# A gated graph network on eight cores: second graph's rests in pairs, reset rests first, rows by two queues, a tail without GpSimd sums

## The chip, the cores and the metric

The kernel runs on all eight cores of one Trainium2 chip (four cores to a die). The batch of 16 graphs is split, two graphs to a core; no core talks to another. The time is the device time of an execution, in microseconds, which is that of the slowest core. Engines are named as in the profile: PE is TensorE, PEld its weight loads, DVE is VectorE, ACT is ScalarE, POOL is GpSimd, SP is SyncE; SPq is SP's queue of DMA issues.

## The reference

Three steps of a gated graph network on x (16 graphs, 512 nodes, 256 features), then a residual and a layer norm; all in float32. The two aggregation matrices of the original are the same adjacency here.

```python
def _L0_gnn_ref(x, in_mat, out_mat, w3_w, w3_b, u3_w, u3_b, w4_w, w4_b, w5_w, w5_b, u5_w, u5_b):
    h = x
    for _ in range(3):
        a_in = jnp.einsum('nm,bmd->bnd', in_mat, h)
        a_out = jnp.einsum('nm,bmd->bnd', out_mat, h)
        av = jnp.concatenate([a_in, a_out], axis=-1)
        z = jax.nn.sigmoid(_lin(av, w3_w, w3_b) + _lin(h, u3_w, u3_b))
        r = jax.nn.sigmoid(_lin(av, w4_w, w4_b) + _lin(h, u3_w, u3_b))
        hv = jnp.tanh(_lin(av, w5_w, w5_b) + _lin(r * h, u5_w, u5_b))
        h = (1.0 - z) * h + z * hv
    return h
x = _layernorm(x + _L0_gnn_ref(x, adj, adj, ...), axis=-1)
```

## The kernel before

**Units.** A core's work is six units in the order graph 0, graph 1, graph 0, ...: one step of one graph each (`LAST` is 5). A unit aggregates the graph's rows with the adjacency, and then TensorE does, in this order, the state products (u3), the reset gate (w4, added to the state products), the candidate's aggregated part (w5), the update gate (w3 less w4, added to the reset gate's sum) and the candidate's reset part (u5). ScalarE reads each sum through a sigmoid or tanh; VectorE multiplies. Units 0 to 2 aggregate with plain products, units 3 to 5 with seven block products of sums of rows and of adjacency quarters.

**Heads and rests.** A float32 operand is split into a head (a cast by ScalarE to the type TensorE takes, `..._head`) and a rest (what the cast lost, a subtraction by VectorE in `rest`, `..._rest`). Each product is three: head by head, head by rest, rest by head. So each operand passes ScalarE, then VectorE, before TensorE can finish with it: `a` for the aggregated rows, `ht` for the state, `rh` for reset gate times state, `hn` for rows of the state.

**From one unit's state to the next aggregation.** VectorE makes the new state in two halves of features (`times_z`, `plus_kept`) and transposes each half in blocks (`transpose_blocks`) into `v`. SP's queue stores both halves in a DRAM buffer (`bounce`), waits until both have landed (`blocks_stored`), and fetches them back as rows of nodes into `hn` with four DMAs (in `send`). `hn_sent` counts their landings. The rows are wanted two units later, as the graphs alternate, but the splits and sums of rows (`first_sums_of_nodes` and so on) are made in the unit after.

**Order.** Every engine runs an instruction list written out by hand, in program order, and waits on semaphores by count; nothing is reordered. DMA issues stand in the lists of the engines that issue them: before the change all are in SP's.

**What the change touches.** The second graph's aggregation in unit 1: its products with heads (`aggregate_second`) run while the inputs load, chunk by chunk of 128 nodes, and its products of rests by adjacency heads run in `finish_second`, ahead of unit 1's state products, since `x1_rests` makes the rests in unit 0 in the storage of `hn_rest`. Its sums (in `ps_x`) are split by `plain_heads(1)` on ScalarE and `plain_rests(1)` on VectorE in unit 1. In units 3 and 4 VectorE does `reset_rest` between and behind the sums of rows. The tail (unit 5) works in two halves of nodes, so that the first half's gates, candidate and statistics overlap with the second half's products; the sum of the first graph's output with x and its layer norm run beside it. GpSimd sums there: x plus state (`xh`, in unit 4), half of the first graph's output, the second half's `rh_rest`, z times h and xh less that (`kept`); it also computes the powers for the layer norms, which it keeps. TensorE turns the result back into rows by products with an identity (`turn`) and accumulates the kept part and v there.

Of the kernel before, what the change touches and what calls it, by code (L numbers as in the profile page):

```python
# [15 lines left out]
F32 = mybir.dt.float32  # L16
# [11 lines left out]
def gated_graph_resnorm(nc, G, N, D, rows, x_t, u3_t, w4_t, w3_t, w5_t, u5_t, biases, out):  # L28
# [21 lines left out]
    with ExitStack() as ctx:  # L50
# [122 lines left out]
        second_half_y_ready = sem("second_half_y_ready")  # L173
        first_half_y_ready = sem("first_half_y_ready")
# [9 lines left out]
        zh_ready = sem("zh_ready")  # L184
        last_kept_ready = sem("last_kept_ready")
# [21 lines left out]
        zh = hn_sums[:, :, :, :].rearrange("p (k s) c d -> p k (s c d)", k=K)  # L207
# [36 lines left out]
        x1_rest = hn_rest[:, 0:C, :, :].rearrange("p (k s) c d -> p k (s c d)", k=K)  # L244
# [53 lines left out]

        block = ctx.enter_context(nc.Block())

        @block.sync
        def _(sp):
# [36 lines left out]
            sp.wait_ge(out_ready, 1)  # L339
# [10 lines left out]
        def _(pool):  # L350
# [9 lines left out]
            for k in range(K):  # L360
                pool.wait_ge(h_ready, 2 * (LAST - G) + k + 1)
                nc.gpsimd.tensor_tensor(xh[:, k, :], xt[:, 1, k, :], ht[:, 1, k, :], ALU.add).then_inc(xh_ready, 1)  # L362


            pool.wait_ge(hn_sent, 16 * Q * LAST)
            chunks = slice(CH, C)
            nc.gpsimd.tensor_tensor(first_graph[:, chunks], first_graph[:, chunks], moved[:, chunks], ALU.add
                                    ).then_inc(second_half_y_ready, 1)


            for k in range(K):
                cols = half_cols(1)

                pool.wait_ge(rh_head_ready, 2 * LAST + K + k + 1)
                nc.gpsimd.tensor_tensor(rh_rest[:, k, cols], rh[:, k, cols], rh_head[:, k, cols].bitcast(F32), ALU.subtract
                                        ).then_inc(rh_rest_ready, 1)

# [15 lines left out]

            cols, h = half_cols(1), state(LAST)
            for k in range(K):

                pool.wait_ge(z_ready, 2 * LAST + K + k + 1)
                nc.gpsimd.tensor_tensor(zh[:, k, cols], z[:, k, cols], h[:, k, cols], ALU.mult).then_inc(zh_ready, 1)
            for k in range(K):

                pool.wait_ge(zh_ready, k + 1)
                pool.wait_ge(xh_ready, k + 1)
                nc.gpsimd.tensor_tensor(kept[:, k, cols], xh[:, k, cols], zh[:, k, cols], ALU.subtract
                                        ).then_inc(last_kept_ready, 1)
# [13 lines left out]
        def _(pe):  # L418
# [31 lines left out]
            def finish_second():  # L450

                pe.wait_ge(x1_rest_ready, C)
                for k in range(K):
                    for c in range(C):
                        last = aggregate(ps_x, k, x1_place(x1_rest, c)[:, k, :], adj_head, c, last=c == C - 1)
                    last.then_inc(agg_done, 1)
# [91 lines left out]
            def first_reset_gate():  # L548
# [6 lines left out]
                for o in range(K):  # L555
# [10 lines left out]
                    last.then_inc(r_done, 1)  # L566

# [67 lines left out]
            candidate(0, ps_v)  # L635
# [7 lines left out]
            for u in range(1, LAST):  # L643
                if u < G:
                    finish_second()
# [27 lines left out]
            candidate(LAST, ps_last[1], second, range(1, K * K))  # L673

# [9 lines left out]
            reset_candidate(LAST, ps_last[1], second, half=1)  # L684

# [19 lines left out]
        def _(act):  # L705
# [9 lines left out]
            def candidate(u, outputs=range(K)):  # L715
# [4 lines left out]
                for o in outputs:  # L720
# [3 lines left out]
                                         ).then_inc(v_ready, 1)  # L724

# [87 lines left out]
            def first_unit():  # L813
# [10 lines left out]
                reset_head(0, 1)  # L824
                for o in range(K):
# [3 lines left out]
                act.wait_ge(x1_rest_ready, C)  # L829
                first_state_head(1)  # L830
# [18 lines left out]
            def plain_gathers(u):  # L849
                plain_heads(u)  # L850
# [6 lines left out]
            def unit(u):  # L857
# [5 lines left out]
                for o in range(K):  # L863
                    reset_gate(u, o)
# [13 lines left out]
            def last_candidate(half):  # L878
                for o in range(K):
# [26 lines left out]
            for k in range(K):  # L906
                act.wait_ge(blocks_stored[k], 16 * LAST)
# [11 lines left out]

            act.wait_ge(offset_ready, 1)  # L920
            for c in range(C):
                normalised = rows_raw[:, c, 0:D]
                last = nc.scalar.activation(normalised, normalised, ACT.Identity, bias=offset[:, 0, c:c + 1],
                                            scale=rstd[:, 0, c:c + 1])
            last.then_inc(out_ready, 1)

            last_candidate(1)
# [468 lines left out]
```

## Time and profile before

| | us |
|---|---|
| median of 2 runs (133.72, 134.65) | 134.18 |
| profiled execution, its own time | 135.03 |
| its span, first to last instruction, slowest core (core 5) | 133.2 |
| spans of cores 0 to 7 | 132.3, 133.1, 131.8, 131.6, 130.0, 133.2, 130.8, 131.9 |
| busy on core 5: TensorE, VectorE, ScalarE, GpSimd | 124.1, 100.1, 75.4, 13.0 |

The profiled execution lasted 1.8 us longer than its longest span, since a span leaves out what precedes the first and follows the last instruction. Times in the rows below count from the start of a core's span. The start to start distance of two products is what TensorE pays for the first; its shown end is modelled. Lines such as L950 or L1107 are those of helpers that many steps share, so rows are read by their tiles.

### The profile page before, as it was taken

Reading aid. Unit: us, or ns where it says so; the run is one execution under the profiler, and the core shown is the slowest. Engines: PE = TensorE matmul, PEld = TensorE weight load, DVE = VectorE, ACT = ScalarE, POOL = GpSimd, SP = SyncE. Lnnn points to the kernel's source line nnn. Section 1 sums busy time; section 2 is a strip of 40 time slices with the busy share of each in tenths; the row PEclk is TensorE's granted clock in tenths of the full one; section 3 lists DMA queues with packets and bytes.
Section 4 is the critical chain, followed back from the end, with each engine's and each line's share of the span. In section 5 each row is a group of like instructions: output and inputs, shape, how many; then the busy total and the mean of one; then the engine's idle time right before and its main releaser. Section 6 shows DMA issues by size and latency. Waiting matters only on the chain.

```text
span 133.2 us, 1848 instructions; the slowest of 8 cores (130.0 to 133.2 us)
## 1 busy us (share of the span) xinstructions
PE 124.1 (93%) x646; PEld 104.6 (78%) x646; DVE 100.1 (75%) x202; ACT 75.4 (57%) x147; POOL 13.0 (10%) x21
## 2 busy tenths in 40 slices
PE   6979979999989999999999999999999999999760
PEld 6946746888858888888889888799788898999650
DVE  0436469997947789768999944999949998479871
ACT  4224155769625671576595454985366944447751
POOL 2000000000000000000000000017000000047950
PEclk9999999999999999999999999999999999999998
DMA  4989980000055002440000531002350005500044
GB/s 149 205 271 335 321 271 24 5 0 0 0 160 157 0 0 82 117 124 0 0 0 6 151 100 62 0 0 79 88 149 0 5 2 157 154 9 0 0 157 157
DMA packets 11112, 11.65 MB, mean 87 GB/s; under 512 B 864, under 2 KB 9184, under 8 KB 11104
## 3 DMA queue, kind: packets, MB, share of 16 engines
q1 hardware_dynamic: 11104, 11.54, 29.2%
q8 instruction: 5, 0.08, 0.3%
q14 instruction: 3, 0.02, 0.0%
HBM read 7.87 MB, written 3.67 MB: 87 GB/s over the span
## 4 chain that ended last, share of the span: by engine, by line
PE 66%; DMA 10%; DVE 9%; issue 4%; POOL 4%; ACT 2%; SPq 2%; POOLq 1%; DVEq 0%; ACTq 0%
DMA xt<-in_x_t 10%; PE ps_r L538 8%; PE ps_r L544 7%; PE ps_r L546 7%; PE ps_r L545 7%; PE ps_v L544 6%; PE ps_v L545 5%; PE ps_v L546 5%; PE ps_agg L420 4%; PE ps_agg L477 3%; PE ps_agg L479 3%; PE ps_agg L487 3%; PE ps_v L604 3%; PE ps_r L550 2%; DVE ht_rest L950 2%
## 5 line engine op out<-in xcount | busy, mean ns | idle before, releaser
L544 PE MATMUL ps_r<-a_head,w_head 128*128 128x512 f32 (+1 forms) x52 | 18.7, 360 | 0.6 <-DVE a_rest L950 0.6
L546 PE MATMUL ps_r<-a_head,w_rest 128*128 128x512 f32 (+1 forms) x52 | 18.5, 357 | 0.0
L545 PE MATMUL ps_r<-a_rest,w_head 128*128 128x512 f32 (+1 forms) x52 | 18.5, 357 | 0.0
L790 ACT ACTIVATE r<-ps_r,bias 128x512 f32<-128x512 f32 (+1 forms) x14 | 8.8, 628 | 12.2 <-PE ps_r L546 12.1
L1107 DVE TENSOR_TENSOR rh<-r,ht 128x512 f32<-128x512 f32 (+1 forms) x10 | 6.9, 696 | 7.2 <-ACT r L790 7.2
L544 PEld LDWEIGHTS ps_r<-a_head,w_head 128*128 128x128 f32 x52 | 9.8, 189 | 2.7 <-issue 1.0
L362 POOL TENSOR_TENSOR xt<-xt,ht 128x512 f32<-128x512 f32 x2 | 3.0, 1488 | 88.7 <-DVE ht L1130 88.7
L546 PEld LDWEIGHTS ps_r<-a_head,w_rest 128*128 128x128 f32 x52 | 9.8, 189 | 1.4
L545 PEld LDWEIGHTS ps_r<-a_rest,w_head 128*128 128x128 f32 x52 | 9.8, 189 | 1.3
L538 PE MATMUL ps_r<-ht_head,u_head 128*128 128x512 f32 x24 | 9.5, 397 | 0.7 <-ACT ht_head L756 0.7
L801 ACT ACTIVATE z<-ps_r,bias 128x512 f32<-128x512 f32 (+1 forms) x14 | 8.7, 625 | 1.8 <-PE ps_r L546 1.7
L538 PE MATMUL ps_r<-ht_rest,u_head 128*128 128x512 f32 x24 | 9.5, 395 | 0.2 <-DVE ht_rest L950 0.2
L477 PE MATMUL ps_agg<-adj_head,hn_head 128*128 128x256 f32 x36 | 9.4, 284 | 0.0
L538 PE MATMUL ps_r<-ht_head,u_rest 128*128 128x512 f32 x24 | 9.4, 392 | 0.0
L479 PE MATMUL ps_agg<-adj_rest,hn_head 128*128 128x256 f32 x36 | 9.4, 283 | 0.0
L544 PE MATMUL ps_v<-a_head,w_head 128*128 128x512 f32 (+1 forms) x24 | 8.9, 372 | 0.0
L546 PE MATMUL ps_v<-a_head,w_rest 128*128 128x512 f32 (+1 forms) x24 | 8.9, 372 | 0.0
L545 PE MATMUL ps_v<-a_rest,w_head 128*128 128x512 f32 (+1 forms) x24 | 8.9, 371 | 0.0
L796 ACT CAST rh_head<-rh 128x512 fp32r<-128x512 f32 (+1 forms) x14 | 7.6, 556 | 2.1 <-DVE rh L1107 2.1
L723 ACT ACTIVATE v<-ps_v,bias 128x512 f32<-128x512 f32 x10 | 6.9, 705 | 1.3 <-PE ps_v L604 0.9
L950 DVE TENSOR_TENSOR rh_rest<-rh,rh_head 128x512 fp32r<-128x512 f32 (+1 forms) x12 | 7.5, 642 | 0.1
L1130 DVE TENSOR_TENSOR ht<-v,kept 128x512 f32<-128x512 f32 x10 | 7.2, 721 | 0.1
(158 smaller groups left out, 321.8 us busy)
## 6 DMA issues: line engine op xcount, KB each, us to landing
bounce<-v SPq DMA_DIRECT2D x10, 256.0 KB, 2.6
hn<-bounce SPq DMA_DIRECT2D x20, 128.0 KB, 2.9
rows_raw<-in_rows SPq DMA_DIRECT2D x3, 512.0 KB, 9.2
w_raw<-in_w_t SPq DMA_DIRECT2D x3, 512.0 KB, 13.5
xt<-in_x_t SPq DMA_DIRECT2D x2, 512.0 KB, 13.6
u_raw<-in_u_t SPq DMA_DIRECT2D x2, 256.0 KB, 11.8
out<-rows_raw SPq DMA_DIRECT2D x1, 512.0 KB, 3.4
out<-hn SPq DMA_DIRECT2D x2, 256.0 KB, 2.1
```

Of the source, the lines that this page charges most:

```text
L477: nc.tensor.matmul(acc, hn_head[:, h, c, :], adj_head[:, a, c, :], start=c == 0 and not joins, stop=False, skip_group_check=joins)
L479: nc.tensor.matmul(acc, hn_head[:, h, c, :], adj_rest[:, a, c, :], start=False, stop=False, skip_group_check=joins)
L538: nc.tensor.matmul(ps_r[:, o, :], weights[:, k, o * P:(o + 1) * P], state_part[:, graph(u), k, :], start=n % 6 == 0, stop=n % 6 == 5)
L544: nc.tensor.matmul(out_, whole, head[:, k, nodes], start=first, stop=False, skip_group_check=joins)
L545: nc.tensor.matmul(out_, whole, rest[:, k, nodes], start=False, stop=False, skip_group_check=joins)
L546: return nc.tensor.matmul(out_, low, head[:, k, nodes], start=False, stop=last, skip_group_check=joins)
L723: nc.scalar.activation(v[:, o, :], ps_v[:, o, :], ACT.Tanh, bias=bias[:, 2, o:o + 1]).then_inc(v_ready, 1)
L790: nc.scalar.activation(r[:, o, nodes], ps_r[:, o, nodes], ACT.Sigmoid, bias=bias[:, 1, o:o + 1]).then_inc(r_ready, 1)
L796: nc.scalar.copy(rh_head[:, k, nodes], rh[:, k, nodes]).then_inc(rh_head_ready, 1)
L801: nc.scalar.activation(z[:, o, nodes], ps_r[:, o, nodes], ACT.Sigmoid, bias=bias[:, 0, o:o + 1]).then_inc(z_ready, 1)
L950: return nc.vector.tensor_tensor(out_, whole, head.bitcast(F32), ALU.subtract)
L1130: nc.vector.tensor_tensor(ht[:, graph(u - 1), o, :], v[:, o, :], kept[:, o, :], ALU.add).then_inc(h_ready, 1)
```

## The change

- SP fetches only half of the rows (two of four DMAs); ScalarE's list waits for the stored blocks itself and fetches the other half (`fetch_second_rows`): between the two reset gates in units 1 and 2, ahead of them in units 3 to 5.
- The second graph's rests are made in the chunk loop, in the storage of `rh_rest`; their products stand in pairs (`second_by_rests`) between the gates of unit 0. VectorE waits for the last pair (`agg_done`) before it writes unit 0's `rh_rest`. The split of unit 1's sums moves to the end of unit 0 on both engines, and graph 1's state head on ScalarE ahead of unit 0's update gate.
- Units 3 and 4 do `reset_rest` before the sums of rows, as unit 2 did.
- In the tail GpSimd's sums go. VectorE makes xh, both halves of the first graph's output and the second half's rests; it subtracts h from the candidate in both halves, and TensorE adds xh itself as it turns. The second half's candidate products stand ahead of the first half's transposes. ScalarE's four normalisations of the first graph stand one before and three after the second tanh of the second half, and one normalisation of the second graph moves to VectorE.

```diff
+        x1_rest = rh_rest
+        def fetch_rows(queue, blocks):
+            for j in blocks:
+                queue.dma_start(hn[E * j:E * (j + 1), :, :], bounce[:, j, :].rearrange("(q e) f -> e q f", q=Q)
+                                ).then_inc(hn_sent, 16)
...
-                for j in range(Q):
-                    sp.dma_start(hn[E * j:E * (j + 1), :, :], bounce[:, j, :].rearrange("(q e) f -> e q f", q=Q)
-                                 ).then_inc(hn_sent, 16)
+                fetch_rows(sp, range(0, Q // 2))
...
-            sp.wait_ge(out_ready, 1)
+            sp.wait_ge(out_ready, C)
...
-            def finish_second():
+            def second_by_rests(c):
+                pe.wait_ge(x1_rest_ready, c + 1)
+                for k in range(K):
+                    last = aggregate(ps_x, k, x1_place(x1_rest, c)[:, k, :], adj_head, c, last=c == C - 1)
+                    if c == C - 1:
+                        last.then_inc(agg_done, 1)
...
                     last.then_inc(r_done, 1)
+                    second_by_rests(o)
...
-            candidate(0, ps_v)
+            for o in range(K):
+                candidate(0, ps_v, pieces=range(K * o, K * o + K))
+                second_by_rests(K + o)
...
             candidate(LAST, ps_last[1], second, range(1, K * K))
+            reset_candidate(LAST, ps_last[1], second, half=1)
...
+            pe.wait_ge(xh_ready, K)
             for k in range(K):
-                pe.wait_ge(last_kept_ready, k + 1)
                 for c in range(CH, C):
-                    turn(c, k, kept, start=True, stop=False)
+                    turn(c, k, xh, start=True, stop=False)
...
+            def fetch_second_rows(u):
+                for k in range(K):
+                    act.wait_ge(blocks_stored[k], 16 * u)
+                fetch_rows(act, range(Q // 2, Q))
...
                 reset_head(0, 1)
+                act.wait_ge(x1_rest_ready, C)
+                first_state_head(1)
                 for o in range(K):
                     update_gate(0, o)
                     update_complement(o)
-                act.wait_ge(x1_rest_ready, C)
-                first_state_head(1)
+                plain_heads(1)
...
                     gathers(u)
-                for o in range(K):
-                    reset_gate(u, o)
+                    fetch_second_rows(u)
+                reset_gate(u, 0)
+                if u < PLAIN:
+                    fetch_second_rows(u)
+                reset_gate(u, 1)
...
+            last_candidate(1, range(1))
             act.wait_ge(offset_ready, 1)
+            normalise_first(range(1))
+            last_candidate(1, range(1, K))
+            normalise_first(range(1, C))
...
                 rest(plain(adj_rest, c), chunk_quarters(c), plain(adj_head, c)).then_inc(adj_rest_ready, 1)
+                dve.wait_ge(x1_head_ready, c + 1)
+                rest(x1_place(x1_rest, c), x1_chunk(c), x1_place(x1_head, c)).then_inc(x1_rest_ready, 1)
...
+                dve.wait_ge(agg_done, K * G)
                 for k in range(K):
                     reset_rest(0, k)
-                x1_rests()
+                first_state_rest(1)
                 for k in range(K):
                     keep(0, k)
-                first_state_rest(1)
+                plain_rests(1)
...
-                if u < PLAIN:
-                    for k in range(K):
-                        reset_rest(u, k)
+                for k in range(K):
+                    reset_rest(u, k)
...
+                for k in range(K):
+                    new_state_plus_x(k)
...
+                first_graph_y(0)
+                for k in range(K):
+                    reset_rest(u, k, half_cols(1), 1)
+                first_graph_y(1)
+                for half in range(HALVES):
+                    dve.wait_ge(first_y_ready, half + 1)
+                    measure_first(half)
...
+                for k in range(K):
+                    less_h(1, k)
+                    last_by_z(1, k)
                 for c in range(CH):
                     measure(c)
                 moments(0)
```

## Rows read from the trace of the kernel before

**Rows 1.** Core 5 by stretch: length, busy us (instructions) by engine, clock, DMA.

```profile
37.50:56.70 19.20, 19.07 (x84) 15.85 (x85) 14.31 (x23) 9.84 (x17) 0.00 (x0) 1.00 0.29 80
...
113.30:133.20 19.90, 14.62 (x118) 13.86 (x116) 12.79 (x40) 10.67 (x24) 9.26 (x12) 0.98 0.25 80
```

**Rows 2.** View of cores: span and mean granted TensorE clock.

```profile
core 4: 130.0 us, clock 0.994
```

**Rows 3.** Timeline, TensorE, core 5: start, us, line, tiles, count [idle <-releaser].

```profile
32.36 1.98 PE L420 MATMUL ps_x<-adj_head,hn_rest 128*128 128x512 f32 x8
...
37.62 0.47 PE L544 MATMUL ps_r<-a_head,w_head 128*128 128x512 f32 x1 [0.57 <-DVE a_rest L950]
...
45.88 0.39 PE L544 MATMUL ps_v<-rh_head,u_head 128*128 128x512 f32 x1
```

**Rows 4.** Timeline, VectorE, core 5, units 0 and 1.

```profile
28.22 1.42 DVE L950 TENSOR_TENSOR hn_rest<-rows_raw,ht_head 128x256 fp32r<-128x256 f32 x4
...
32.95 0.68 DVE L1124 TENSOR_TENSOR v<-v,z 128x512 f32<-128x512 f32 x1
...
36.19 0.71 DVE L1135 STREAM_TRANSPOSE v<-ht 128x512 f32<-128x512 f32 x1
...
36.83 1.25 DVE L950 TENSOR_TENSOR a_rest<-ps_x,a_head 128x512 fp32r<-128x512 f32 x2
...
43.18 1.29 DVE L950 TENSOR_TENSOR rh_rest<-rh,rh_head 128x512 fp32r<-128x512 f32 x2
```

**Rows 5.** Timeline, TensorE, core 1: units 0 and 3.

```profile
22.01 0.47 PE L544 MATMUL ps_v<-a_head,w_head 128*128 128x512 f32 x1 [0.80 <-DVE w_rest L950]
...
82.20 0.47 PE L544 MATMUL ps_v<-rh_head,u_head 128*128 128x512 f32 x1 [0.40 <-DVE rh_rest L950]
```

**Rows 6.** Timeline, VectorE, core 1: loading and unit 3.

```profile
14.04 1.29 DVE L950 TENSOR_TENSOR ht_rest<-xt,ht_head 128x512 fp32r<-128x512 f32 x2 [0.85 <-ACT ht_head L756]
...
81.37 0.69 DVE L950 TENSOR_TENSOR rh_rest<-rh,rh_head 128x512 fp32r<-128x512 f32 x1
```

**Rows 7.** Timeline, ScalarE, core 5, units 0, 1 and the last.

```profile
30.43 0.68 ACT L806 ACTIVATE zbar<-ps_r,bias 128x512 f32<-128x512 f32 x1
...
33.52 0.59 ACT L762 CAST a_head<-ps_x 128x512 fp32r<-128x512 f32 x1 [0.21 <-PE ps_x L420]
...
40.65 0.69 ACT L790 ACTIVATE r<-ps_r,bias 128x512 f32<-128x512 f32 x1 [0.67 <-PE ps_r L546]
...
117.89 0.47 ACT L790 ACTIVATE r<-ps_r,bias 128x256 f32<-128x256 f32 x1 [0.24 <-PE ps_r L546]
```

**Rows 8.** SP's queue, core 5: issues, and all fetches by tile (min/median/max ns).

```profile
36.93 0.51 SPq L313 DMA_DIRECT2D bounce<-v  x1
...
39.85 1.76 SPq L318 DMA_DIRECT2D hn<-bounce  x4
...
L318 SPq DMA_DIRECT2D hn<-bounce x20: 308/429/1867, 39.8 to 114.5; - x20
...
130.80 0.36 SPq L345 DMA_DIRECT2D out<-hn  x1
```

**Rows 9.** Timeline, TensorE, core 5: unit 3 and the tail.

```profile
84.70 0.47 PE L544 MATMUL ps_v<-rh_head,u_head 128*128 128x512 f32 x1
...
124.10 0.68 PE L681 MATMUL ps_x<-identity,v 128*128 128x128 f32 x4 [0.49 <-DVE v L1270]
```

**Rows 10.** Timeline, VectorE, core 5, tail.

```profile
117.68 1.54 DVE L1107 TENSOR_TENSOR rh<-r,ht 128x256 f32<-128x256 f32 x1 [0.83 <-ACT r L790]
...
122.20 0.75 DVE L1259 TENSOR_TENSOR v<-v,ht 128x256 f32<-128x256 f32 x2
...
129.23 0.17 DVE L1298 TENSOR_SCALAR var_eps<-mean_var 128x2 f32<-128x2 f32 x1
```

**Rows 11.** Timeline, GpSimd, core 5, tail.

```profile
117.65 1.29 POOL L367 TENSOR_TENSOR rows_raw<-rows_raw,hn 128x512 f32<-128x512 f32 x1 [24.48 <-DMA hn<-bounce]
...
122.30 1.20 POOL L379 TENSOR_TENSOR rstd<-var_eps,minus_half 128x4 f32<-128x4 f32 x1 [0.84 <-DVE var_eps L1298]
```

More of the change, by code:

```diff
@@ L357, in _ @@
                                     ).then_inc(identity_ready, 1)
-            for k in range(K):
[L361 to L376, printed above, removed]
             def inverse_deviations(g, part):
@@ L391, in _ @@
             offsets(0, slice(0, C))
[L394 to L404, printed above, removed]
             for half in range(HALVES):
@@ L682, in _ @@
                                         identity[:, :]).then_inc(turned, 1)
-            reset_candidate(LAST, ps_last[1], second, half=1)
             def turn(c, k, part, **group):
@@ L849, in plain_gathers @@
             def plain_gathers(u):
-                plain_heads(u)
+                if u >= G:
+                    plain_heads(u)
                 for k in range(K):
@@ L876, in unit, with last_candidate @@
                     last_nodes_head(u)
-            def last_candidate(half):
-                for o in range(K):
+            def last_candidate(half, outputs=range(K)):
+                for o in outputs:
                     act.wait_ge(v_done, 2 * LAST + K * half + o + 1)
@@ L904, in _ @@
             gathers(LAST)
-            for k in range(K):
-                act.wait_ge(blocks_stored[k], 16 * LAST)
+            fetch_second_rows(LAST)
             for half in range(HALVES):
@@ L1057, in adjacency_sums_rest @@
                      ).then_inc(adj_sums_rest_ready, 1)
-            def x1_rests():
-                for c in range(C):
-                    dve.wait_ge(x1_head_ready, c + 1)
-                    rest(x1_place(x1_rest, c), x1_chunk(c), x1_place(x1_head, c)).then_inc(x1_rest_ready, 1)
             def first_state_rest(g):
@@ L1183, in plain_state @@
                 transpose_blocks(u, 1)
-                if u < G:
-                    plain_rests(u)
-                else:
+                if u >= G:
                     first_adjacency_sums()
@@ L1203, in unit @@
                         state_rest(u, 1 - graph(u), k)
-                if u < PLAIN:
-                    for k in range(K):
-                        reset_rest(u, k)
+                for k in range(K):
+                    reset_rest(u, k)
                 if u + 1 < PLAIN:
                     plain_rows_rests(u)
-                elif u < PLAIN:
+                else:
                     first_sums_of_nodes(u)
@@ L1276, in last_unit @@
                 for k in range(K):
-                    dve.wait_ge(v_ready, 2 * u + K + k + 1)
-                    nc.vector.tensor_tensor(v[:, k, cols], v[:, k, cols], z[:, k, cols], ALU.mult).then_inc(last_times_z, 1)
-                for k in range(K):
                     for c in range(CH, C):
@@ L1283, in last_unit @@
                 moments(1)
-                c = C - 2
-                dve.wait_ge(last_rstd_ready, 2)
-                nc.vector.tensor_scalar(last_rows(c), ps_turned[c], mean_var[:, 1, c, 0:1], rstd[:, 1, c:c + 1],
-                                        ALU.subtract, ALU.mult).then_inc(last_ready[1], 1)
+                for half in range(HALVES):
+                    c = half * CH + 1 - half
+                    dve.wait_ge(last_rstd_ready, half + 1)
+                    nc.vector.tensor_scalar(last_rows(c), ps_turned[c], mean_var[:, 1, c, 0:1], rstd[:, 1, c:c + 1],
+                                            ALU.subtract, ALU.mult).then_inc(last_ready[half], 1)
             def measure_first(half):
```

73 lines of the change are left out of this document (30 added, 43 removed).

## The prediction

> **What bounds the kernel now.** I read the busy time by stretch first. From 37.5 to 113.3 us TensorE is the bound: in the stretch of unit 1 it works 19.07 of 19.20 us at full granted clock, and the next stretches look alike; only the last one, the tail, has TensorE idle for a quarter of its time [rows 1]. The change takes no product away, so a gain can only come from TensorE's few waits, from the loading before 17.5 us and from the tail. The cores differ: core 5 ended last with 133.2 us, core 4 needed 130.0 [rows 2], and core 5 is late because its node features landed late, which the change leaves alone.
>
> So I went along TensorE's timeline, in search of two products that start further apart than their pitch. Eight products of 512 columns take 1.98 us from 32.36, the last one alone 0.39: a pitch of 0.227 us [rows 3]. The waits on core 5 are these. At the start of unit 1 the reset gate starts at 37.62, where 32.36 and the pitch of 8 + 12 products make it 36.89: **0.73 lost**, to the split a_rest, which VectorE did at 36.83, behind the second block transpose of 36.19 [rows 3, 4]. In unit 3 a short wait for rh_rest. In the tail, below. Core 1 shows what others lose: in unit 3 TensorE waits 0.40 for rh_rest at 82.20 and again three products later, 0.89 in all by starts against pitch, in unit 4 nearly the same; and 0.80 at 22.01 for a weight's rest [rows 5]. The cause of the first two is on VectorE: rh_rest of 81.37 stands behind sums of rows, and those behind the fetched rows [rows 6].
>
> **The change, part by part.**
>
> *Second graph's rests while loading.* The four rests (1.42 us for four, 0.34 of pitch each [rows 4]) move from unit 0 into the chunk loop. VectorE has gaps there: between chunks, and 0.85 us on core 1 before the first state rest of 14.04 [rows 6]. Cost 0; with no cover it would be up to 4 × 0.34 = 1.4 us ahead of the state products.
>
> *Eight products moved forward.* The pairs go between the gates of unit 0: 8 × 0.227 = 1.82 us, the same work at another place. All that follows in unit 0 comes 1.82 us later by the clock, but unit 1's state products start at 34.17 as before, since nothing stands between any more. On a core that waits at 22.01 for the weight's rest, the first two pairs (4 × 0.227 = 0.91) fill the 0.80: **gain 0.8 on core 1, 0 on core 5**. The new wait of VectorE for the last pair (its operand lies in rh_rest now): TensorE wants the rests 12 products ahead of 34.17, at 31.45, and the pair ends another 12 ahead, with its own end near 28.9; two rests of 0.65 then end near 30.2: hidden, with 1.2 us to spare; the new state's split and kept stand behind it and are wanted after 34.
>
> *Splits of unit 1's sums at the end of unit 0.* The 0.73 goes: a_head and a_rest are done at about 34.9, two us before 36.89. **Gain 0.73 on every core.** But what they overtake is late next. The last zbar of unit 0 moves from 30.43 to 32.25 and ends at 32.93; then ScalarE does two casts of 0.59 (to 33.9) before the two tanh, so the first ends at 34.55; VectorE has meanwhile done kept and two a_rest (to 34.85) [rows 4, 7]. The new state's products and transposes took 3.95 us, from 32.95 to the second transpose's end at 36.90 [rows 4], so they now end at 34.8 + 3.9 = 38.7, 1.8 later, while TensorE's reset gate starts 0.73 earlier.
>
> *Rows fetched by two queues.* ScalarE's queue now stands still until both blocks are stored, and issues two DMAs, between the two halves of unit 1's reset gate. The second store was issued at 36.93 and the first fetch at 39.85: 2.92 later [rows 8]. Now 38.73 + 2.92 = 41.65. An issue by ScalarE isn't in the trace; SP's four take 1.76 us, and its twenty 0.31 to 1.87, median 0.43 [rows 8]. I take SP's median: 0.85 for two, since the transfers are the same; the ends are 0.3 and 1.9 for one, and two at the low end would take 0.25 off the wait. So r of the second half, at 40.65 before [rows 7], 39.9 with TensorE's earlier start, comes at 42.5: 2.6 late. Behind it on its queue are both rh_head casts, and behind those on VectorE two state rests, two rh_rest. The slack: the first rh_rest ended at 43.18 + 0.69 = 43.87 and its product started at 45.88: 2.0 [rows 3, 4]. So **a new wait of 2.6 - 2.0 = 0.6 us on TensorE in unit 1** (0.2 if the stores land 0.4 sooner, 2.0 with one issue at 1.87). In units 3, 4 and 5 ScalarE's wait falls in time in which it waits for the reset gate anyway; in unit 2 the stores have long landed, and VectorE wants the half that is fetched late only after four rests: 0. Earlier landing buys 0.85 us of issue time at most, for VectorE and ScalarE, not for TensorE.
>
> *Reset rests before row sums.* In units 3 and 4 rh_rest needs no fetched row, so the waits go: **gain 0.3 on core 5 (around 84.70 [rows 9]), 1.75 on core 1**. The sums lose up to 1.2 us of VectorE ahead of them, but two rests that stood between them are gone.
>
> *Tail without GpSimd sums.* Now on VectorE: two xh sums (2 × 0.6, while it waits for the last unit's first r: hidden), half a row sum (0.6), two rests (0.7), two subtractions of h (0.7), and on TensorE the second half's candidate ahead of the turns. What goes: VectorE's slow instructions beside GpSimd. Its rh of 117.68 takes 1.54 beside GpSimd's row sum of 117.65, where 128x256 sums of 122.20 take 0.75 for two [rows 10, 11]; later ones lose some tenths. Chained by these durations: rh to 118.8 (its second r, at 117.89, takes 0.47 [rows 7]), y and rests to 120.7, statistics and moments to 122.84 (0.55 later than now), first half's y to 124.84, second half to 126.62 (tanh at 125.72 sets its middle), first half's statistics 127.8, second's 129.0: **against 129.23 a gain of 0.2** [rows 10]. TensorE drops out: its 0.49 wait of 124.10 [rows 9] is filled by products, but VectorE's chain is the end. On core 1, whose present tail is 0.5 longer from the same product on, 0.6. Bounds: 0.3 worse if the stores, now closer together (the first graph's leaves 1.1 later), disturb the last one of 130.80 [rows 8]; 0.9 better on cores with the longest tail.
>
> Here the trace and a page meet. Rows: GpSimd's power of 122.30 takes 1.20, and VectorE's two-input sums beside it keep their 0.75 for two [rows 10, 11]. The Trainium skill's page "SBUF — State Buffer", section "Who interferes with whom", says that a VectorE instruction with two SBUF inputs and a GpSimd one that reads SBUF exclude each other for the whole instruction. By that rule (the Trainium skill's) the 1.54 agrees; but the power, which stays, would block VectorE as well, and the tail would lose. By the rows it doesn't.
>
> **Sum.** Core 5: -0.73 + 0.6 - 0.3 - 0.2 = -0.6, so the profiled execution's 135.03 (span 133.2 and 1.8 around it) would be 134.4. Core 1: -0.73 + 0.6 - 1.75 - 0.8 - 0.6 = -3.3. The slowest core of an execution is one with late loads (gain 0.6) or with such waits (up to 3.3); I take 1.0 off the median of 134.18, which lies 0.85 below the profiled time: **133.2 us**, 0.7% faster.
>
> **Rivals.** *The wait in unit 1 doesn't reach TensorE*, and the slowest core is one like core 1: 0.73 + 1.2 + 0.4 = 2.3 off, **131.9**. For: the slack is 2.0 against 2.6, near enough; against: every item of the 2.6 is a queue order, not luck. *Slower: ScalarE's issue is dear.* At 1.87 for one of two, r of unit 1 comes 4.0 late and TensorE waits 2.0: core 5 gets +2.0 - 0.73 - 0.3 - 0.2 = +0.8, **134.9**. It decides from 1.2 us of added wait. For: SP shows such an issue; against: its median is a quarter of that [rows 8]. *GpSimd's power blocks VectorE*: the sums that fall into its 1.20 us move behind it, and the tail gets about 0.7 worse instead of 0.2 better: **134.1**. Against: the rows just read. That is what the rule of the Trainium skill's page "SBUF — State Buffer" would do here. *It doesn't do what it says*: rows land no earlier with two queues; TensorE wouldn't see it, 133.2 stays.
>
> **Numbers.** Chances: forecast (132.5 to 133.9) 0.57, the wait that doesn't reach TensorE 0.2, dear issue 0.15, power 0.08. The range takes in both outer rivals: 131.7 to 134.9. The measurement can't tell less than about 2% from no change (131.5 and 136.9): faster by more 0.10, from the most favourable part of the first rival; slower by more 0.05, if two issues are dear in several units; same 0.85.
>
> **What would show it.** After: TensorE without a gap between unit 1's state products and its reset gate; a new gap there ahead of the first product of rh_rest, r of the second half late behind two DMA issues on ScalarE; no gap ahead of rh products in units 3 and 4; VectorE's rh at 0.42 in the tail, the last moments near 129 less what was gained before. Wrong if ScalarE's issues cost something else, if VectorE's longer tail isn't covered as chained, or if a core's loading is disturbed by the four rests.

## The result, and the profile after

The changed kernel takes 132.57 us (median of 11 runs, 132.14 to 134.44), the kernel before beside it on the same chip 134.19 us: ratio 0.9876, 95% interval 0.9855 to 0.9897. It is 1.24% or 1.6 us faster, within the 2% that counted as no change. The profiled execution took 132.39 us, 2.1 of them outside its span.

The view of cores [rows 2]: all eight now lie within 1.1 us, where core 5 stood 3.2 above core 4.

```profile
core 0: 130.3 us, clock 0.994
...
core 3: 129.2 us, clock 0.989
```

By stretch, core 0, same columns as [rows 1]: the units from 54.5 us on have TensorE without a pause. What it loses lies in unit 1 and in the tail.

```profile
34.70:54.50 19.80, 19.38 (x86) 15.69 (x85) 15.22 (x25) 10.03 (x18) 0.00 (x0) 1.00 0.29 81
54.50:73.30 18.80, 18.80 (x103) 16.31 (x102) 17.53 (x33) 13.60 (x26) 0.00 (x0) 1.00 0.19 54
73.30:92.00 18.70, 18.70 (x104) 16.26 (x103) 15.47 (x30) 11.77 (x24) 0.00 (x0) 1.00 0.22 59
...
110.70:130.30 19.60, 13.96 (x117) 13.74 (x115) 14.15 (x48) 10.27 (x23) 3.15 (x5) 0.96 0.27 81
```

The timeline of core 0 around unit 1, all engines, answers to [rows 3, 4, 7, 8]:

```profile
34.50 0.39 PE L507 MATMUL ps_r<-ht_head,u_rest 128*128 128x512 f32 x1
34.73 0.39 PE L513 MATMUL ps_r<-a_head,w_head 128*128 128x512 f32 x1
...
35.84 0.71 DVE L1114 STREAM_TRANSPOSE v<-ht 128x512 f32<-128x512 f32 x1
...
36.36 0.68 ACT L765 ACTIVATE r<-ps_r,bias 128x512 f32<-128x512 f32 x1
39.20 0.86 ACTq L297 DMA_DIRECT2D hn<-bounce  x2
40.11 0.69 ACT L765 ACTIVATE r<-ps_r,bias 128x512 f32<-128x512 f32 x1 [3.07 <-DMA bounce<-v]
...
41.44 1.28 DVE L932 TENSOR_TENSOR ht_rest<-ht,ht_head 128x512 fp32r<-128x512 f32 x2
42.65 1.28 DVE L932 TENSOR_TENSOR rh_rest<-rh,rh_head 128x512 fp32r<-128x512 f32 x2
...
42.66 0.39 PE L515 MATMUL ps_r<-a_head,w_rest 128*128 128x512 f32 x1
43.48 0.47 PE L513 MATMUL ps_v<-rh_head,u_head 128*128 128x512 f32 x1 [0.42 <-DVE rh_rest L932]
...
43.27 1.14 ACT L759 CAST hn_head<-hn 128x512 fp32r<-128x512 f32 x2 [1.09 <-DMA hn<-bounce]
```

The reset gate follows the state products at the pitch (34.50, 34.73): the 0.73 of [rows 3] is gone, on all eight cores. ScalarE's second r waits 3.07 us, first for the stores, then behind two DMA issues; behind it come the state rests, then rh_rest, and TensorE starts 0.82 after the product before, 0.59 over its pitch. The eight cores show 0.58 to 0.63 here: the new wait that was predicted at 0.6.

Unit 3 of core 1, against [rows 5, 6]: the rests now come before the sums, and TensorE no longer waits.

```profile
76.92 1.29 DVE L932 TENSOR_TENSOR rh_rest<-rh,rh_head 128x512 fp32r<-128x512 f32 x2
78.13 0.42 DVE L973 TENSOR_TENSOR hn_sums<-hn 128x256 f32<-128x256 f32 x1
...
80.36 0.39 PE L513 MATMUL ps_v<-rh_head,u_head 128*128 128x512 f32 x1
```

The tail of core 0, against [rows 10, 11]: rh takes 0.42 instead of 1.54, and beside GpSimd's power of 1.19 VectorE's sums keep their 0.75 for two.

```profile
115.68 0.42 DVE L1086 TENSOR_TENSOR rh<-r,ht 128x256 f32<-128x256 f32 x1 [0.29 <-ACT r L765]
...
119.90 0.76 DVE L1213 TENSOR_TENSOR v<-v,ht 128x256 f32<-128x256 f32 x2
120.57 0.75 DVE L1221 TENSOR_TENSOR v<-v,z 128x256 f32<-128x256 f32 x2
...
120.00 1.19 POOL L360 TENSOR_TENSOR rstd<-var_eps,minus_half 128x4 f32<-128x4 f32 x1 [118.50 <-DVE var_eps L1289]
```

To compare kernels whose loading differs by chance, TensorE's timeline is cut at starts of products: **load** from unit 0's first state product to unit 1's reset gate, **unit 1** from that gate to unit 2's, **units 1-4** from it to the last unit's, **tail** from there to the end. The table has the median of the eight cores of one profiled execution (smallest to largest), and the ratio to the kernel before. The runs were made on more than one chip; each ratio is to the kernel before on the same chip. The profiled execution of pairs and splits alone was a disturbed one, so that row has no stretches.

| kernel | load | unit 1 | units 1-4 | tail | ratio (95%) |
|---|---|---|---|---|---|
| before | 19.66 | 19.18 | 75.88 (75.32-77.24) | 20.34 | 1 |
| after | 18.58 | 19.77 | 75.95 (75.89-76.12) | 19.67 | 0.9876 (0.9855-0.9897) |
| after, again | 18.70 | 19.76 | 75.95 (75.87-76.92) | 19.62 | 0.9897 (0.9862-0.9932) |
| unit 1 fetched by SyncE | 18.75 | 20.12 | 77.01 (76.06-77.99) | 19.59 | 0.9886 (0.9841-0.9930) |
| wait alone | 18.87 | 19.90 | 76.71 (75.80-77.55) | 19.57 | 0.9894 (0.9841-0.9947) |
| four issues | 18.62 | 20.71 | 77.35 (76.84-78.25) | 19.61 | 0.9933 (0.9892-0.9975) |
| reset rests first | 18.94 | 19.04 | 75.74 (75.55-76.61) | 19.65 | 0.9859 (0.9808-0.9909) |
| state rests last | 19.10 | 19.04 | 75.93 (75.11-77.19) | 19.57 | 0.9899 (0.9865-0.9933) |
| one queue | 18.74 | 19.87 | 77.15 (75.83-78.85) | 19.66 | 0.9934 (0.9892-0.9977) |
| rows early | 18.39 | 19.04 | 75.19 (75.18-75.21) | 19.60 | 0.9764 (0.9729-0.9799) |
| before + pairs, splits | | | | | 1.0049 (1.0006-1.0093) |
| before + two queues | 19.61 | 19.18 | 75.56 (75.30-76.74) | 20.18 | 0.9928 (0.9896-0.9961) |
| before + reset rests | 19.48 | 19.17 | 75.47 (75.31-76.54) | 20.05 | 0.9895 (0.9860-0.9929) |
| before + tail | 19.15 | 19.17 | 76.23 (75.42-76.61) | 19.77 | 0.9877 (0.9840-0.9915) |

### The profile page after: what moved, and what is told of

Same layout as the page of the kernel before. It is cut to its first block, busy times and chain, and to the rows that moved or that the text cites. A ratio compares the mean times of both kernels' runs of the same rounds, so it can differ in the third digit from the quotient of the medians.

```text
span 130.3 us, 1851 instructions; the slowest of 8 cores (129.2 to 130.3 us)
## 1 busy us (share of the span) xinstructions
PE 122.4 (94%) x646; PEld 105.0 (81%) x646; DVE 101.6 (78%) x210; ACT 74.3 (57%) x146; POOL 3.9 (3%) x12
## 4 chain that ended last, share of the span: by engine, by line
PE 68%; DMA 10%; DVE 10%; issue 3%; ACT 3%; SPq 2%; POOL 1%; ACTq 1%; POOLq 1%; DVEq 0%
DMA xt<-in_x_t 9%; PE ps_r L507 8%; PE ps_r L515 6%; PE ps_r L514 6%; PE ps_r L513 6%; PE ps_v L513 5%; PE ps_v L515 5%; PE ps_v L514 5%; PE ps_agg L389 4%; PE ps_agg L446 3%; PE ps_agg L448 3%; PE ps_agg L456 3%; PE ps_v L574 3%; PE ps_r L519 2%; DMA bounce<-v 2%
## 5 line engine op out<-in xcount | busy, mean ns | idle before, releaser
L1086 DVE TENSOR_TENSOR rh<-r,ht 128x512 f32<-128x512 f32 (+1 forms) x10 | 5.9, 585 | 6.7 <-ACT r L765 6.7
L932 DVE TENSOR_TENSOR rh_rest<-rh,rh_head 128x512 fp32r<-128x512 f32 (+1 forms) x14 | 8.2, 612 | 2.1 <-PE ps_x L389 1.8
L1103 DVE TENSOR_TENSOR v<-v,z 128x512 f32<-128x512 f32 x10 | 6.9, 688 | 0.5 <-ACT v L692 0.4
L448 PEld LDWEIGHTS ps_agg<-adj_rest,hn_head 128*128 128x128 f32 x36 | 6.8, 189 | 0.6
```

Of the source, the lines that this page charges most:

```text
L448: nc.tensor.matmul(acc, hn_head[:, h, c, :], adj_rest[:, a, c, :], start=False, stop=False, skip_group_check=joins)
L932: return nc.vector.tensor_tensor(out_, whole, head.bitcast(F32), ALU.subtract)
L1103: nc.vector.tensor_tensor(v[:, o, :], v[:, o, :], z[:, o, :], ALU.mult).then_inc(v_times_z, 1)
```

## The experiments

The first four go at the new wait in unit 1: is it ScalarE's queue, and what is it worth?

**Unit 1 fetched by SyncE.**

```diff
-                fetch_rows(sp, range(0, Q // 2))
+                fetch_rows(sp, range(0, Q if u == 1 else Q // 2))
...
-                if u < PLAIN:
+                if 1 < u < PLAIN:
                     fetch_second_rows(u)
```

> The changed kernel, except that in unit 1 SyncE issues all four fetches and ScalarE neither waits for the stores nor issues. My theory (ScalarE's queue order makes TensorE's new wait of 0.58 to 0.63 us ahead of unit 1's first product of rh): r of the second half comes right behind the first, near 37.7 instead of 40.1, the wait is gone on all eight cores, and the time falls from 132.5 by 0.6 to 0.7 to about 131.8, ratio to the kernel before 0.982 to 0.983 (the changed kernel has 0.9876). Rival: the wait is swallowed later, by VectorE's chain in the tail or by later loads, so that taking it out gives nothing: 0.9876. Second rival: SyncE's four issues land the rows of unit 1 some 0.9 us later and unit 2 pays for it: a gap ahead of unit 2's aggregation, ratio above 0.9876.

Its timeline, core 0:

```profile
37.11 0.69 ACT L765 ACTIVATE r<-ps_r,bias 128x512 f32<-128x512 f32 x1 [0.60 <-PE ps_r L515]
...
38.80 1.77 SPq L297 DMA_DIRECT2D hn<-bounce  x4
...
45.05 1.14 ACT L759 CAST hn_head<-hn 128x512 fp32r<-128x512 f32 x2 [5.87 <-DMA hn<-bounce]
...
45.72 0.50 PE L389 MATMUL ps_agg<-adj_head,hn_head 128*128 128x512 f32 x1 [0.48 <-ACT hn_head L759]
...
55.03 0.47 PE L513 MATMUL ps_r<-a_head,w_head 128*128 128x512 f32 x1 [0.83 <-DVE a_rest L932]
...
68.26 0.39 PE L446 MATMUL ps_agg<-adj_head,hn_head 128*128 128x256 f32 x1 [0.43 <-ACT rh L704]
```

The wait is gone, r comes at once, so the mechanism holds; but the time doesn't fall (0.9886; the changed kernel had 0.9897 in the next series, on the same chip). Three waits stand in its place: for the rows themselves (45.72, on three cores), at unit 2's reset gate (55.03; 0.2 to 1.0 over the pitch, on all eight) and at unit 3's start (68.26; about 0.55, on all eight). The second rival was right.

**Wait alone**: ScalarE waits for the stores in unit 1, SyncE issues all four.

```diff
-                fetch_rows(sp, range(0, Q // 2))
+                fetch_rows(sp, range(0, Q if u == 1 else Q // 2))
...
-                fetch_rows(act, range(Q // 2, Q))
+                if u > 1:
+                    fetch_rows(act, range(Q // 2, Q))
```

> The changed kernel, except that in unit 1 ScalarE still waits for both stores between the halves of the reset gate, but issues nothing there; SyncE issues all four fetches. By my theory the delay has two parts, the wait (r of the second half from about 37.7 to 39.2) and the two issues (0.86 us, to 40.1). Without the issues the second rest of r times h ends near 43.1 instead of 43.9, against TensorE's readiness at 42.9: a wait of about 0.2 is left, time near 132.1, ratio near 0.985. Rival (the wait for the stores is the whole cost, an issue from ScalarE is asynchronous and free): TensorE's wait stays at 0.6, ratio 0.9876.

r came at 38.94 on core 0 after 2.15 us of waiting, TensorE's wait fell to nothing (0.2 was expected), so the two issues were the part that did not fit into the slack; and again unit 2's gate pays, 0.8 to 1.0 over the pitch on five cores, and unit 3's start, 0.55 to 0.6 on all eight. No gain in time.

**Four issues**: ScalarE issues all four in unit 1.

```diff
-                fetch_rows(sp, range(0, Q // 2))
+                if u > 1:
+                    fetch_rows(sp, range(0, Q // 2))
...
-                fetch_rows(act, range(Q // 2, Q))
+                fetch_rows(act, range(0 if u == 1 else Q // 2, Q))
```

> The changed kernel, except that in unit 1 ScalarE issues all four fetches and SyncE none. If an issue costs ScalarE's queue 0.43 us each as the trace shows (0.86 for two), r of the second half comes 0.86 later still, and TensorE's wait in unit 1 grows from 0.6 to about 1.45 us: time near 133.4, ratio near 0.994. Rival (what holds r back is the landing of the stores alone, and issues are free): the wait stays at 0.6, ratio 0.9876. Second rival (an issue of ScalarE's is dear, 1.87 as one of SyncE's was): the wait grows by up to 3.7 us, ratio above 1.00.

```profile
39.03 1.79 ACTq L297 DMA_DIRECT2D hn<-bounce  x4
40.87 0.69 ACT L766 ACTIVATE r<-ps_r,bias 128x512 f32<-128x512 f32 x1 [4.16 <-issue]
...
44.24 0.47 PE L514 MATMUL ps_v<-rh_head,u_head 128*128 128x512 f32 x1 [0.97 <-DVE rh_rest L933]
```

Four issues take ScalarE 1.79 us, as they took SyncE 1.76 [rows 8]: 0.45 each. The wait ahead of rh grew to 1.13 on each of the eight cores, and 0.26 to 0.42 came six products earlier: 1.4 to 1.55 together, as the first theory had it. The dear issue is ruled out here. Six cores also wait 0.4 to 0.6 at unit 3's start.

**Reset rests first**: unit 1's rests of r times h ahead of the state rests.

```diff
-                if u < PLAIN:
+                if u < PLAIN and u > 1:
                     for k in range(K):
                         state_rest(u, 1 - graph(u), k)
                 for k in range(K):
                     reset_rest(u, k)
+                if u == 1:
+                    for k in range(K):
+                        state_rest(u, 1 - graph(u), k)
```

> The changed kernel, except that in unit 1 VectorE makes the two rests of r times h ahead of the two rests of the new state, which stood in front of them. ScalarE's fetch stays between the halves of the reset gate, so r of the second half stays at 40.1. If the wait is a matter of slack in VectorE's queue, the rests end near 42.1 and 42.8 instead of 43.3 and 43.9, TensorE is ready at 42.9, and its wait falls from 0.6 to 0.1 or nothing: ratio 0.982 to 0.984. Rival (the second rounded half of r times h on ScalarE is itself late, so the order on VectorE doesn't matter): the wait stays above 0.4, ratio 0.986 to 0.988.

The wait is gone at r's old time (40.30 on core 0): unit 1 takes 19.04 instead of 19.76. Of that 0.7, units 1-4 keep 0.2 (75.74 against 75.95): 0.3 to 0.6 came back at unit 3's start, and on two cores 0.2 and 0.75 at unit 2's gate. The ratio, 0.9859, can't be told from the changed kernel's.

So a wait of 0.6 that is real, and worth nothing that these runs can show: something else is due right behind it. The next four asked whether that is the fetched rows.

**After, again**, unaltered:

> The changed kernel once more, unaltered, as the yardstick of the runs beside it. Both theories: ratio 0.985 to 0.990, TensorE's wait of about 0.6 ahead of unit 1's first product of rh on every core. If the late rows of the earlier runs are a matter of the chip, this one too shows the rows of unit 1 landing 4 to 6 us after their first fetch, on some cores after 44 us, and waits of 0.2 to 1.0 us ahead of unit 2's reset gate; if they come from taking the wait of unit 1 away, it shows none.

Ratio 0.9897. The rows of unit 1 land at 42.9 to 45.6 us, late on some cores, yet no core waits at unit 2's gate; three wait 0.2 to 0.6 at unit 3's start. So the chip delivers late rows here, and unit 1's wait of 0.6 covers most of it: it was slack.

**One queue**: SyncE alone fetches, in every unit (send() and ScalarE's order as in the kernel before).

> The changed kernel with the fetches as in the kernel before: SyncE issues all four, ScalarE none, in every unit; all else changed. By the prediction's step the two queues cost 0.6 us and buy TensorE nothing: 0.6 faster than the changed kernel, ratio near 0.983. The new theory, from the run in which SyncE fetched alone in unit 1: the rows are the next thing late; with four issues in a row (1.77 us instead of 0.86) they land some 0.9 us later, and TensorE waits 0.5 to 1.6 us in unit 2 and at unit 3's start instead of 0.6 in unit 1: ratio 0.987 to 0.993, not faster than the changed kernel.

Core 4 of it:

```profile
39.59 1.76 SPq L314 DMA_DIRECT2D hn<-bounce  x4
...
45.26 1.14 ACT L750 CAST hn_head<-hn 128x512 fp32r<-128x512 f32 x2 [5.16 <-DMA hn<-bounce]
46.30 0.68 ACT L767 ACTIVATE z<-ps_r,bias 128x512 f32<-128x512 f32 x1
...
53.24 1.25 DVE L1012 TENSOR_TENSOR adj_sums<-rows_raw 128x512 f32<-128x512 f32 x2
54.41 1.28 DVE L921 TENSOR_TENSOR a_rest<-ps_agg,a_head 128x512 fp32r<-128x512 f32 x2
...
55.24 0.47 PE L510 MATMUL ps_r<-a_head,w_head 128*128 128x512 f32 x1 [0.86 <-DVE a_rest L921]
```

This is the chain that the prediction missed. The rows are cast on ScalarE ahead of z and zbar; late rows make z late, z the new state, the new state VectorE's transposes and adjacency sums, and behind these a_rest, for which TensorE waits 1.02 over its pitch. Unit 1's gate stood at 35.11, the fetch 4.5 us behind it; in the kernel before it is 2.2 behind [rows 3, 8]. With one queue units 1-4 take 77.15, with two 75.95: in these two profiled executions the second queue is worth 1.2 us at the median core, including the 0.6 that it costs in unit 1. Both executions (135.48 and 134.36 us) lie above the medians of their kernels, 134.38 and 133.56; by these it is worth 0.8. The two ratios, 0.9934 and 0.9897, point the same way, but their intervals overlap.

The traces show the bound core by core. Five runs have no wait ahead of rh in unit 1: this one, unit 1 fetched by SyncE, wait alone, reset rests first and state rests last. Where the last of unit 1's rows lands at most 8.98 us behind unit 1's gate, unit 1 takes 19.04 us; where it lands later, unit 1 is longer by just as much, within 0.01 us, on all 27 such cores of the 40 (0.21 for a landing at 9.19, 1.09 at 10.07, 2.03 at 11.01). A wait of TensorE in unit 1 shifts that limit: the unaltered kernel of the run above, with its 0.6, shows no wait at unit 2's gate for landings up to 9.60, and of the run with four issues only the two cores with landings at 10.78 and 11.32 wait there.

Unit 3's start has a limit of its own, 8.32. Take the landing as before, less what unit 1 took over 19.04: where that is over 8.32, unit 2 is longer than its 18.82 by just as much, within 0.03 us (state rests last apart, where VectorE's order in unit 2 differs). So the wait came back in reset rests first, with landings at 8.58 to 9.73. It stayed away in the changed kernel: its rows land at 8.4 to 8.7, and less unit 1's wait that is 7.7 to 8.0. In the kernel before the rows land 6.6 to 8.2 behind unit 1's gate.

**Pairs and splits alone** on the kernel before (x1_rest in the chunk loop and in rh_rest's tile, second_by_rests(), plain_heads(1) and plain_rests(1) at the end of first_unit()).

> The kernel before with one part of the change alone: the second graph's rests while loading, its eight products in pairs in the first unit, and the splits of unit 1's sums at the end of unit 0. By the prediction 0.73 on every core and 0.8 more on a core that waits for a weight's rest: ratio 0.989 to 0.995, and no gap at unit 1's reset gate. The new theory: TensorE reaches unit 2 up to 0.7 us earlier while the new state's stores leave 1.8 us later, so that on cores whose rows land late a wait in unit 2 takes the gain back: ratio 0.994 to 1.002.

Slower: 1.0049, interval 1.0006 to 1.0093, where 0.73 us of gain and more was predicted; at the slow end of what the new theory allowed, or beyond. One execution was traced, of 136.39 us, near the upper end of its runs (134.31 to 136.55), so it shows places better than sizes. The 0.73 at unit 1's gate is gone on all eight cores, the first fetch stands 4.5 us behind that gate as with one queue, the rows land 9.15 to 10.7 behind it, over the limit of 8.98, and the same two waits have come: 0.2 to 1.0 at unit 2's gate and 0.54 to 0.59 at unit 3's start, on all eight. Core 4:

```profile
55.28 0.47 PE L544 MATMUL ps_r<-a_head,w_head 128*128 128x512 f32 x1 [0.84 <-DVE a_rest L955]
```

**State rests last**: as reset rests first, and in unit 2 the state rests behind the sums.

```diff
...
                     third_sum_of_nodes(u)
+                    if u < PLAIN:
+                        for k in range(K):
+                            state_rest(u, 1 - graph(u), k)
                     rows_ahead_rests(u)
```

> The changed kernel, except that VectorE makes the two rests of the new state behind the rests of r times h in unit 1, and in unit 2 behind the sums of the fetched rows as well; the fetches stay on two queues. Theory (the bound of units 1 and 2 is the chain from the stores over the fetched rows, VectorE's sums and ScalarE's casts to z and the snapshot, and the state rests stand in it): TensorE's wait of 0.6 in unit 1 goes, as in the run with that alone, and the wait of 0.3 to 0.6 at unit 3's start goes too, since the sums start 1.1 us earlier: 0.5 to 1.0 us below the changed kernel, ratio 0.980 to 0.984. Rival: the rows themselves land too late, so that the sums start no earlier, and it is no better than the run with the rests first in unit 1 alone, ratio 0.985 to 0.987.

Unit 3's start lost its wait, yet unit 3's gate took 0.3 on five cores and unit 4's start 0.6 to 1.2 on four: no gain, and the rival's ratio was missed as well (0.9899). Another order on VectorE only moves the wait.

**Rows early**: the rows come from a buffer that is filled while loading, and the fetches wait for the transposes alone. The kernel leaves out that the aggregation sees the new state.

```diff
-                    sp.wait_ge(blocks_stored[k], 16 * u)
+                sp.wait_ge(blocks_ready, K * u)
...
-                queue.dma_start(hn[E * j:E * (j + 1), :, :], bounce[:, j, :].rearrange("(q e) f -> e q f", q=Q)
+                queue.dma_start(hn[E * j:E * (j + 1), :, :], other[:, j, :].rearrange("(q e) f -> e q f", q=Q)
```

> The changed kernel, but the rows are fetched from a second buffer, filled once while loading with the second graph's x, and the fetches wait for the transposes only, not for the stores to land; the stores are still made, in number and size nothing else differs. So it leaves out that the aggregation sees the new state, and the rows come about 2 us earlier in every unit. Theory (the landing of the rows is the bound of units 1 to 4, and every wait that is taken away elsewhere comes back behind it): TensorE's waits in unit 1, ahead of unit 2's reset gate and at the start of units 3 and 4 all go, on every core; from unit 1's reset gate to the last unit's it takes about 75.1 us instead of 75.6 to 76.9, and the time falls 0.8 to 1.3 below the changed kernel's, ratio 0.980 to 0.984. Rival (those waits come from VectorE's and ScalarE's order and not from the rows): they stay, ratio 0.988 to 0.990.

```profile
36.40 0.85 ACTq L299 DMA_DIRECT2D hn<-other  x2
...
42.10 1.15 ACT L763 CAST hn_head<-hn 128x512 fp32r<-128x512 f32 x2 [2.57 <-DMA hn<-other]
...
53.36 0.39 PE L511 MATMUL ps_r<-ht_head,u_rest 128*128 128x512 f32 x1
53.58 0.39 PE L517 MATMUL ps_r<-a_head,w_head 128*128 128x512 f32 x1
```

Every wait in units 1 to 4 is gone on every core; 75.18 to 75.21 on all eight. The ratio is 0.9764, lower than the 0.980 to 0.984 expected, with the same products and casts, one store more while loading, and ScalarE's fetch still between the halves of the reset gate. That fetch stands 1.85 us behind unit 1's gate instead of 4.5, since ScalarE no longer waits for the stores, and so unit 1's wait goes as well. The last rows land 7.3 to 8.2 us behind that gate, where the changed kernel has 8.4 to 8.7 and its second trace up to 9.6: about one us sooner, not the two expected, but within both limits, 8.98 and 8.32. The landing of the rows is what units 1 to 4 run against; for units 3 and 4 this run alone shows it. Of the 1.5 us between the two ratios (0.9764 and 0.9876), 0.76 shows in units 1 to 4 at the median core and 0.9 at the slowest; where the rest lies isn't shown.

**Two queues alone**, **reset rests alone**, **tail alone**, each on the kernel before:

> The kernel before with the two fetching queues alone. The prediction's step: ScalarE's wait ends there with the stores, about when r of the second half is due anyway, and earlier rows buy TensorE nothing: 0, ratio 0.998 to 1.002. The new theory (the rows' landing is the next bound): the rows land some 0.9 us earlier, VectorE's row sums with them, and what stands behind these in units 3 and 4 as well: 0.3 to 1.0 us faster, ratio 0.992 to 0.998.

> The kernel before with the reset rests ahead of the row sums alone. The prediction's step: TensorE's waits for the rests of r times h in units 3 and 4 go, 0.3 us on a core like the profiled one, 1.75 on the one that lost most: ratio 0.987 to 0.998. Rival: the sums, now behind the rests, delay ScalarE's casts and z by as much, and a wait at the start of the next unit takes its place: ratio 0.998 to 1.002.

> The kernel before with the tail alone: no sums on GpSimd, the second half's last products ahead of the turns. The prediction's step: 0.2 to 0.6 us faster, ratio 0.9955 to 0.9985; from the last unit's first reset product to the end about 19.7 us instead of 19.9 to 20.9, and VectorE's first rh of the second half takes about 0.42 us instead of 1.5. Rival (GpSimd's power keeps VectorE's two-input sums out for its 1.2 us): the sums that fall into it take 0.8 to 1.6 us, and the tail is no shorter, ratio 1.000 to 1.003.

Each alone gains: 0.7, 1.05 and 1.2%. Two queues: unit 1 stays at 19.18, as predicted, and the rows land 3.9 to 4.7 us after the first fetch of unit 1 instead of 4.4 to 5.7. Of its gain of 1.0 us, the traces show 0.3 in units 1 to 4 and 0.16 in the tail at the median; the rest isn't placed. Reset rests: inside the predicted 0.3 to 1.75 us. The waits ahead of rh products in units 3 and 4 are gone on all eight cores; two cores wait 0.2 to 0.4 at units' starts and gates instead, as the rival had it. Of the 1.4 us, units 1 to 4 show 0.4 at the median, the tail 0.3. The tail's gain of 1.65 us is three to eight times the predicted one; 0.57 of it is the tail itself. Another part was in rows that were not looked at: GpSimd's two sums of x and h stood in unit 4. The kernel before, core 5 (timeline of GpSimd and VectorE):

```profile
89.56 1.67 POOL L362 TENSOR_TENSOR xt<-xt,ht 128x512 f32<-128x512 f32 x1 [88.05 <-DVE ht L1130]
...
90.63 1.16 DVE L1130 TENSOR_TENSOR ht<-v,kept 128x512 f32<-128x512 f32 x1
...
92.67 0.78 DVE L956 TENSOR_TENSOR r<-rh 128x256 f32<-128x256 f32 x1
```

and the tail alone, core 0, at the same place:

```profile
89.08 0.65 DVE L1096 TENSOR_TENSOR ht<-v,kept 128x512 f32<-128x512 f32 x1
...
90.60 0.38 DVE L922 TENSOR_TENSOR r<-rh 128x256 f32<-128x256 f32 x1
```

0.9 us of VectorE in unit 4, and with it TensorE's waits there: from unit 4's gate to the last unit's, all eight cores take 18.67, where the kernel before has up to 19.64. Unit 3's waits for rh, which the sums of x and h don't touch, are still there on five cores. How the rest of the 1.65 divides between that, the tail and the loading isn't settled.

## Why the prediction was right in its sum, and in which steps it was wrong

The time, 132.57 against 133.2 and just inside the forecast's lower end of 132.5, and the direction were right, and so was the picture of unit 1. By its time alone the result lies as near to the first rival's 131.9; what rules that rival out is the new wait in the trace. Two terms had the wrong sign, the tail's was several times too small, and the parts don't add up. That these errors nearly cancelled is luck.

- *Rests while loading, products moved*: right as far as the loading shows it. That stretch fell by 1.52 on core 1, where 0.73 + 0.8 were predicted, and by 1.16 on core 5, where 0.73 was; from 19.66 to 18.58 at the median.
- *"Gain 0.73 on every core"*, from the splits at the end of unit 0: wrong. The gap went, but the change alone made the kernel 0.5% slower. The prediction saw that the new state comes 1.8 us later and TensorE 0.7 earlier, and followed that only to r and rh in unit 1. It also moves the stores, the fetches and so the rows, by about 2.3 us against TensorE, and these had less slack (landings at 6.6 to 8.2 against limits of 8.98 and 8.32, so some 0.1 to 1.7 at the nearer one): z of the same unit stands behind their casts.
- *"Earlier landing buys 0.85 us of issue time at most, for VectorE and ScalarE, not for TensorE"*: this is the step that failed. The wait of 0.6 in unit 1 came in the predicted size and place, and its chain was right (fetch 4.5 us after the gate, predicted 4.8; r 5.4, predicted 5.6). But the earlier rows are worth more: alone the two queues gain 0.7%, not 0, and in the whole kernel they gain about 0.8 us in the median times, where the prediction had a loss of 0.6.
- *Reset rests ahead of sums*: right in place and in range, though less than a third of the gain is seen in units 1 to 4.
- *Tail*: mis-sized. The profiled core had the shortest tail of the eight (19.87, median 20.34), and the sums of x and h were costed at their new place only, not at the place in unit 4 that they left.
- *Sum*: adding the terms assumed that each wait is a loss by itself. The four parts measured alone make -3.4 us (0.66 - 0.97 - 1.41 - 1.65, from the ratios and 134.2 us); together they gave 1.6. In the one trace of each, three of them have a shorter unit 4 (up to 19.64 before, on two cores; 18.83, 19.28 and 18.67 at most in two queues, reset rests and tail alone), so they may remove the same wait; and what is left runs against the rows. That this is the whole difference is argued, not measured.

The rivals: the wait did reach TensorE; ScalarE's issue isn't dear in unit 1; two queues do land the rows earlier; and GpSimd's power doesn't block VectorE. The Trainium skill's page "SBUF — State Buffer", section "Who interferes with whom", has a two-input VectorE instruction and a GpSimd one that reads SBUF shut each other out; the trace agrees for the 128x512 sums (1.16 instead of 0.65), and disagrees for the power of 128x4, beside whose 1.19 us, as the profile has them, VectorE's 128x256 sums go on at 0.75 for two. The Trainium skill's page "DMA: Bandwidth & Descriptors", section "Issuing engines are not separate DMA queues", says that a second issuing engine saves sequencer time alone, usually small beside the DMA. The trace agrees on the kind of the saving: 0.9 us of issues, against some 4 to 6 us from the first issue to the last landing. Here it counted, since the last of four fetches decides.

## What to carry to other kernels

When a wait goes away, ask what each producer that now comes late feeds, through every queue and DMA up to the next unit, and give each consumer its slack; a wait of TensorE that stands ahead of late data is slack for that data. Measure parts alone and together: parts that remove the same wait don't add up. Cost an operation that changes its place at both places, also where it leaves.

## What the hardware showed that was not expected

In unit 3 one fetch is issued slowly, 1.19 to 2.09 us instead of 0.43, on all eight cores of the kernel before [rows 8]. With two queues it strikes both at once: on core 5 of the changed kernel SyncE's second fetch takes 2.21 us from 73.55 and ScalarE's 2.17 from 73.60; six of eight cores show it, cores 0 and 2 not, and in the run with early rows none does. So it isn't the price of an issue; its cause is open. In the run with state rests last such a stall of ScalarE of 2.47 us preceded the wait of 1.2 at unit 4's start on core 3.

In unit 1 the last of the same four blocks landed between 3.9 and 6.8 us after the first issue over these runs, and between 4.4 and 6.8 on the eight cores of the run with four issues, which run the same program at nearly the same time; what decides that wasn't tried.
